# High and low values side by side in the second phase of a cross-attention kernel, with new orders of work

## The chip, the cores and the metric

The kernel runs on one core of one Trainium2 chip. A core has a matrix engine (TensorE, PE in the profile), a vector engine (VectorE, DVE), an activation engine (ScalarE, ACT), a general engine (GpSimd, POOL) and a queue engine that issues the transfers (SyncE, SP). The metric is the device time of one execution in microseconds (us); lower is better.

## The reference

Two cross-attention layers run one after the other on `x` (8 x 1024 x 512) with a short context `ctx_1024` (8 x 64 x 512), all float32, 16 heads of 32:

```python
# layer 0 (first phase)
q = (x @ Wq + bq);  k = (inp @ Wk + bk);  v = (inp @ Wv + bv)      # split in 16 heads
attn = softmax(einsum('bthd,bshd->bhts', q, k) / sqrt(32))
x = x + einsum('bhts,bshd->bthd', attn, v).reshape(b, t, 512) @ Wo + bo
h = gelu(x @ W1 + b1, approximate=True)                            # 512 -> 2048
x = x + (h @ W2 + b2)                                              # 2048 -> 512
# layer 1 (second phase)
Q = relu(queries @ Wq.T + bq);  K = relu(keys @ Wk.T + bk);  V = relu(values @ Wv.T + bv)
scores = where(key_mask == 0 or above the causal diagonal, NEG, Q K^T / sqrt(32))
out = (softmax(scores) * query_mask) @ V + queries
out = gamma * (out - mean) / (std + EPS) + beta                    # std with ddof=1
```

## The kernel before, in words

**Precision.** A product of two float32 matrices is made of three matmuls in the format float32r: each operand is split in a high part (a copy rounded to float32r) and a low part (the rest), and high x high, high x low and low x high are added up in PSUM. ACT makes the high parts, DVE or POOL the low ones by a subtraction.

**Tiles.** The 8192 tokens are 16 tiles of 512 (`NT` = 16); a tile is kept as four chunks of 128 channels (`C` = 4) by 512 tokens. A chunk holds four heads. Two tiles (`u` = 0 and 1, below the first and the second of a pair) are one batch of 1024 tokens. Tile numbers 0 to 15 are the attention of layer 0, 16 to 31 that of layer 1.

**Two phases.** W1 and W2 don't fit in SBUF with all the rest, so the MLP is done in two halves of 1024 hidden columns. In the first phase `body(0, a, m)` runs the layer-0 attention of tile `a` beside the first half of the MLP of tile `m` = `a` - 1. In the second phase `body(1, a, m)` runs the layer-1 attention of tile `a` beside the second half of the MLP of tile `m` = `a` + 1. `over_periods` calls the bodies; in the second phase 15 tiles (16 to 30) run beside an MLP, and tile 31 alone, in `closing`. Layer-0 attention of tile 0 runs in `opening`, beside the projections of the context to keys and values (`kv_group`). Tiles with `u` = 0 of the second phase apply a causal mask (DVE, lines 949 and 952).

**One tile.** The steps of the attention, per chunk `c`, are: `queries` (12 matmuls, then ACT and DVE or POOL split the result), `score` (12 matmuls of 256 columns), `shift` on DVE (row maximum, line 957, and subtraction, line 959), `exps` on ACT (line 625), `invert` on DVE (sum of the rows and reciprocal, lines 968 to 980), `normalise` on POOL (line 434), `turn` on PE (8 transposes, line 1382), `high_probs` on ACT (line 650) and `low_probs` on DVE (line 987), and `values` on PE (the probabilities times V). In the second phase ACT also copies the key mask into the score bank before each `score` (`preset`, line 633). The MLP steps `first` (12 matmuls, line 1283) and `then` (12 matmuls, line 1305) stand between them; `gelu` on ACT reads what `first` made, `low_hidden` on DVE (line 920) splits it, `add_mlp` on DVE (line 934 or 936) adds what `then` made.

**What sets the order.** Each engine runs its own list of instructions in the order in which `body` writes it, and the engines wait for each other by semaphores. Nothing is reordered at run time. An activation function whose table isn't loaded gets an `ACT_TABLE_LOAD` ahead of it; the compiler puts it there. In the second phase that happens twice in each tile: ahead of the first `exps` and ahead of `gelu(4)`.

**Values, two ways.** In the first phase V's high and low parts lie side by side in one 128-column block `v_cols`: for half `e` of a chunk, 64 columns hold the high parts and the other 64 the low parts. Two matmuls per half (with the high and the low probabilities), four per chunk, fill bank `acc[:, e]`: one half of its rows is the high sum, the other the low sum. ACT then copies the low rows to `o_part` (`low_parts`, line 660) and DVE adds the two (`values`, line 1005). Both banks of `acc` are taken by one chunk. In the second phase V's parts are in `v_hl`, apart, six matmuls per chunk add into the one bank `acc[:, c % 2]` (line 1400), and DVE adds it to the residual `x_res` (line 999).

## Time and profile before

| what | value |
| --- | --- |
| time, median of 3 runs | 2558.79 us (2552.41 to 2559.28) |
| the profiled execution | 2556.97 us, span 2555.2 us |
| instructions | 34124, of them 12232 matmuls |
| PE busy | 97% of the span |
| DVE, ACT, POOL busy | 55%, 47%, 37% |
| chain that ended last | PE 85%, DVE 7%, ACT 3%, issue 2% |
| HBM traffic | 110.25 MB read, 75.76 MB written, 73 GB/s |

The span is what the profile shows from the first to the last instruction; the execution's own time has 1.8 us beside it. A matmul's row of 0.39 us is its time from start to end; matmuls overlap in the pipeline, and the next of the same kind starts some 0.23 us behind. The chain is followed back from the last instruction: at each step to what released it.

### The profile page before, as it was taken

The numbers are of one execution on the slowest core, as the hardware profiler recorded it, in microseconds if no ns is written. First come the engines' busy times: TensorE is split into PE (matmuls) and PEld (weight loads), VectorE is DVE, ScalarE is ACT, GpSimd is POOL, SyncE is SP. The second block draws the span as 40 slices with busy tenths as digits, with TensorE's granted clock in tenths as the row PEclk, the third lists the DMA queues.
The fourth block names the chain that finished last, engine by engine and source line by source line (L and its number), as shares of the span: only waits on it lengthen the run. The fifth ranks groups of instructions, "written<-read, shape, count | busy, mean of one in ns | idle before, by whom it ended". The sixth has DMA issues, their size and how long they took to land.

```text
span 2555.2 us, 34124 instructions
## 1 busy us (share of the span) xinstructions
PE 2485.1 (97%) x12232; PEld 2076.9 (81%) x12232; DVE 1401.1 (55%) x2000; ACT 1213.1 (47%) x1766; POOL 952.5 (37%) x670
## 2 busy tenths in 40 slices
PE   8899999999999999999999999999999999999996
PEld 7688888888888888888878888888888888888885
DVE  6556554565545655456532656555565655556556
ACT  5544444444344443444433455445545554554554
POOL 5532222322323223232222244544444454444445
PEclk9899999999999999999999999999999999999998
DMA  6612222112221122210252111121211111121200
GB/s 228 214 29 72 87 87 82 29 61 86 86 82 40 50 86 86 82 56 34 71 167 93 50 57 35 57 68 66 74 66 59 37 63 55 66 74 66 75 17 34
DMA packets 150894, 187.12 MB, mean 73 GB/s; under 512 B 58032, under 2 KB 66480, under 8 KB 150832
## 3 DMA queue, kind: packets, MB, share of 16 engines
q1 hardware_dynamic: 150832, 186.30, 22.1%
q8 instruction: 38, 0.62, 0.1%
q14 instruction: 24, 0.20, 0.0%
HBM read 110.25 MB, written 75.76 MB: 73 GB/s over the span
## 4 chain that ended last, share of the span: by engine, by line
PE 85%; DVE 7%; ACT 3%; issue 2%; POOL 1%; DMA 1%; SPq 0%; DVEq 0%; ACTq 0%
PE mlp L1283 26%; PE mlp L1305 23%; PE acc L1332 12%; PE acc L1426 7%; PE turned L1382 4%; PE acc L1400 3%; DVE row_max L957 2%; PE scores L1364 2%; DVE probs L959 2%; PE scores L1368 2%; PE scores L1366 2%; PE acc L1408 1%; PE acc L1409 1%; PE acc L1439 1%; ACT g_full L686 1%
## 5 line engine op out<-in xcount | busy, mean ns | idle before, releaser
L434 POOL TENSOR_TENSOR probs<-probs,row_inv 128x1024 f32<-128x1024 f32 x126 | 240.1, 1905 | 747.5 <-DVE row_inv L980 531.7
L920 DVE TENSOR_TENSOR g_lo<-g_full,g_hi 128x512 fp32r<-128x512 f32 x256 | 212.3, 830 | 473.5 <-ACT g_hi L692 473.5
L686 ACT ACTIVATE g_full<-mlp,bias 128x512 f32<-128x512 f32 x256 | 176.1, 688 | 311.5 <-PE mlp L1283 311.3
L625 ACT ACTIVATE probs<-probs 128x1024 f32<-128x1024 f32 x126 | 133.5, 1060 | 355.5 <-DVE probs L959 355.5
L934 DVE TENSOR_TENSOR x_res<-mlp,x_res 128x512 f32<-128x512 f32 x192 | 132.2, 689 | 214.9 <-PE mlp L1305 214.5
L451 POOL TENSOR_TENSOR xo_lo<-x_res,xo_hi 128x512 fp32r<-128x512 f32 x64 | 82.7, 1293 | 347.7 <-ACT xo_hi L700 347.7
L1283 PE MATMUL mlp<-h_hi,w1b_hi 128*128 128x512 f32 x512 | 205.1, 401 | 5.6 <-DVE x_res L934 5.6
L1332 PE MATMUL acc<-xo_hi,wq_hi 128*128 128x512 f32 x512 | 201.3, 393 | 4.0 <-DVE k_lo L1129 2.8
L1305 PE MATMUL mlp<-g_hi,w2b_hi 128*128 128x512 f32 x512 | 203.9, 398 | 0.3
L1283 PE MATMUL mlp<-h_hi,w1a_hi 128*128 128x512 f32 x512 | 201.1, 393 | 2.7 <-ACT g_full L686 2.7
L1283 PE MATMUL mlp<-h_hi,w1a_lo 128*128 128x512 f32 x512 | 200.3, 391 | 0.0
L1305 PE MATMUL mlp<-g_hi,w2a_hi 128*128 128x512 f32 x512 | 199.8, 390 | 0.3
L1305 PE MATMUL mlp<-g_lo,w2b_hi 128*128 128x512 f32 x512 | 200.0, 391 | 0.0
L1305 PE MATMUL mlp<-g_hi,w2b_lo 128*128 128x512 f32 x512 | 200.0, 391 | 0.0
L1283 PE MATMUL mlp<-h_lo,w1a_hi 128*128 128x512 f32 x512 | 200.0, 391 | 0.0
L1283 PE MATMUL mlp<-h_hi,w1b_lo 128*128 128x512 f32 x512 | 199.9, 390 | 0.0
L1283 PE MATMUL mlp<-h_lo,w1b_hi 128*128 128x512 f32 x512 | 199.8, 390 | 0.0
L1332 PE MATMUL acc<-xo_lo,wq_hi 128*128 128x512 f32 x512 | 199.7, 390 | 0.0
L1305 PE MATMUL mlp<-g_lo,w2a_hi 128*128 128x512 f32 x512 | 199.6, 390 | 0.0
L1305 PE MATMUL mlp<-g_hi,w2a_lo 128*128 128x512 f32 x512 | 199.5, 390 | 0.0
L1332 PE MATMUL acc<-xo_hi,wq_lo 128*128 128x512 f32 x512 | 199.2, 389 | 0.0
L968 DVE TENSOR_REDUCE row_sum<-probs 128x16 f32<-128x1024 f32 x126 | 153.5, 1218 | 66.5 <-ACT probs L625 66.5
(183 smaller groups left out, 5974.9 us busy)
## 6 DMA issues: line engine op xcount, KB each, us to landing
x_in<-in_xT SPq DMA_DIRECT2D x16, 1024.0 KB, 7.1
x_res<-in_xT SPq DMA_DIRECT2D x16, 1024.0 KB, 12.4
x_hi_scratch<-h_hi SPq DMA_DIRECT2D x16, 1024.0 KB, 9.1
x_lo_scratch<-h_lo SPq DMA_DIRECT2D x16, 1024.0 KB, 11.1
y_scratch<-x_res SPq DMA_DIRECT2D x16, 1024.0 KB, 4.6
h_hi<-x_hi_scratch SPq DMA_DIRECT2D x16, 1024.0 KB, 5.2
h_lo<-x_lo_scratch SPq DMA_DIRECT2D x16, 1024.0 KB, 7.6
x_res<-y_scratch SPq DMA_DIRECT2D x16, 1024.0 KB, 5.2
```

The costliest lines, as they stand in the source:

```text
L434: pool.tensor_tensor(p3, p3, row_inv[:, c % 2].unsqueeze(2).to_broadcast([P, HEADS, S]), ALU.mult).then_inc(probs_ready, 1)
L451: pool.tensor_tensor(xo_lo[:, c], x_res[:, m.u, c], xo_hi[:, c], ALU.subtract).then_inc(x2_lo_made, 1)
L625: act.activation(probs_of(a, c), probs_of(a, c), ACT.Exp, scale=SCALE).then_inc(exp_made, 1)
L686: act.activation(g_full[:, j % 2], mlp[:, j % 2], ACT.Gelu_apprx_tanh, bias=b1[:, JH * second + j:JH * second + j + 1]).then_inc(gelu_made, 1)
L920: dve.tensor_tensor(g_lo[:, j % 4], g_full[:, j % 2], g_hi[:, j % 4], ALU.subtract).then_inc(g_lo_made, 1)
L934: dve.tensor_tensor(x, mlp[:, g % 2], x, ALU.add).then_inc(y_made, 1)
L968: dve.tensor_reduce(row_sum[:, c % 2], p3, AX_X, ALU.add).then_inc(sum_made, 1)
L1283: mm = pe.matmul(mlp[:, j % 2], w[:, j, c], x[:, c], start=(i == 0), stop=(i == 11))
L1305: mm = pe.matmul(mlp[:, g % 2], w[:, j, c * P:(c + 1) * P], x[:, jj], start=(i == 0), stop=(i == 11))
L1332: mm = pe.matmul(acc[:, c % 2], w[:, k, c * P:(c + 1) * P], x[:, k], start=(i == 0), stop=(i == 11))
L1382: mm = pe.transpose(turned[:, e, b * P:(b + 1) * P], probs_of(a, c)[:, at_col:at_col + P], ident[:])
L1426: mm = pe.matmul(acc[:, c % 2], w[:, k, c * P:(c + 1) * P], x[:, k], start=(i == 0), stop=(i == 11))
```

## The change

V's parts lie side by side in the second phase too. `v_hl` is gone, with the memset that cleared it between the phases, and the loads of V go to `v_cols` in both layers. `values` on PE is four matmuls per chunk in both phases; ACT copies the low rows of all chunks; on DVE the second phase has `add_banks` (two additions of 64 rows, from PSUM to `x_res`) and `add_parts` (one of 128 rows, both operands in SBUF). In the closing tile odd chunks use the two banks of `mlp` (`value_bank`).

Orders also change. On PE, in the first phase, `queries(2)` comes ahead of `score(1)`; in the second, `values(1)` goes behind `first(6)`. On ACT, in the second phase, `preset` for chunk 1 comes ahead of `exps(0)`, and `high_probs(0)` ahead of `queries(3)`. On DVE, in the first phase, `low_queries(2)` comes ahead of `shift(1)`; in the second, `add_mlp(3)` ahead of `shift(3)`. In the opening the last `low_values` of POOL come ahead of `low_kv(12)` and `(13)`, ACT and DVE take the attention's steps ahead of those of the context, and SP stores groups 10 and 11 of the context ahead of the loads of `x_in`, `tri` and `w2a_raw`.

The diff, cut to its core:

```diff
+        def value_bank(a, e, c):
+            return mlp[:, e] if closes(a) and c % 2 else acc[:, e]
...
@@ SP: opening, and body at the last tile of the first phase
+                for g in range(10, 12):
+                    store_kv(g)
                 sp.dma_start(x_in[:], x0_dram[:, :, columns(1)]).then_inc(x_loaded, 16)
...
-                for g in range(10, 13):
-                    store_kv(g)
+                store_kv(12)
...
-                            sp.wait_ge(v_rezeroed, 1)
-                            load_v(*following)
...
@@ POOL: opening
                 low_kv(11)
+                low_values(a, 2)
                 low_kv(12)
-                low_values(a, 2)
+                low_values(a, 3)
                 low_kv(13)
-                low_values(a, 3)
...
@@ ACT: body
+                preset_next(second, a, 0)
                 exps(a, 0)
-                preset_next(second, a, 0)
                 queries(second, a, 2)
                 exps(a, 1)
                 preset_next(second, a, 1)
+                high_probs(a, 0)
                 if second:
                     queries(second, a, 3)
-                high_probs(a, 0)
                 exps(a, 2)
...
                 gelu(second, m, 4)
-                if not second:
-                    low_parts(a, 0)
+                low_parts(a, 0)
                 gelu(second, m, 5)
...
                 gelu(second, m, 7)
+                low_parts(a, 2)
...
+                low_parts(a, 3)
                 x2_high(m, 0)
...
@@ ACT: opening
                 exps(a, 3)
+                low_parts(a, 0)
                 rectify(10)
-                low_parts(a, 0)
+                high_probs(a, 2)
                 values(a, 0)
                 rectify(11)
-                high_probs(a, 2)
                 high_kv(10, kv_masked, 3)
                 low_parts(a, 1)
+                high_probs(a, 3)
+                values(a, 1)
                 high_kv(11, kv_masked, 4)
-                values(a, 1)
-                high_kv(12, kv_masked, 5)
-                high_probs(a, 3)
                 low_parts(a, 2)
...
                 low_parts(a, 3)
+                high_kv(12, kv_masked, 5)
                 values(a, 3)
...
@@ DVE
+            def add_banks(a, c):
...
+                for e in range(2):
+                    rows, other = halves(e)
+                    dve.tensor_tensor(x[rows], value_bank(a, e, c)[rows], x[rows], ALU.add).then_inc(v_added, 1)
+
+            def add_parts(a, c):
...
+                dve.wait_ge(v_added, 2 * n + 2)
+                dve.wait_ge(o_part_made, 2 * n + 2)
+                dve.tensor_tensor(x, x, o_part[:, c % 2], ALU.add).then_inc(v_done, 1)
...
@@ DVE: opening
                 shift(False, a, 3)
+                invert(False, a, 3)
+                values(a, 0)
                 mask_keys(10)
-                invert(False, a, 3)
-                values(False, a, 0)
...
@@ PE: values
-                if second:
-                    if c < 2:
-                        pe.wait_ge(q_read, n + 3)
+                if c == 0:
+                    pe.wait_ge(q_read, n + 4)
+                elif closes(a):
+                    if c == 1:
+                        pe.wait_ge(shifted, 4 * a.n + 4)
                     else:
-                        pe.wait_ge(v_done, n - 4 * NT - 1)
...
+                        pe.wait_ge(v_added, 2 * n - 2)
+                        pe.wait_ge(o_part_made, 2 * n - 2)
                 else:
...
+                    pe.wait_ge(v_added, 2 * n)
+                    if second:
+                        pe.wait_ge(o_part_made, 2 * n)
+                for e in range(2):
+                    bank = value_bank(a, e, c)
+                    pe.matmul(bank, v_cols[:, c, e], pT_hi[:, c % 2, e], start=True, stop=False)
+                    mm = pe.matmul(bank, v_cols[:, c, e], pT_lo[:, c % 2, e], start=False, stop=True)
...
@@ PE: body, first phase, then both
+                    queries(second, a, 2)
                     score(second, a, 1)
-                    queries(second, a, 2)
...
+                turn(second, a, 2)
+                first(second, m, 6)
                 if second:
                     values(second, a, 1)
-                turn(second, a, 2)
-                first(second, m, 6)
                 turn(second, a, 3)
```

Where the order moves, as the programs' lists have it (engine's line, instruction, what it waits for).

ACT in a tile of the second phase, from the first `exps` on (`scores<-neg` is the preset, `probs<-probs` the exponential, `q_full` and `q_hi` are `queries`, `pT_hi` is `high_probs`). Before:

```order
L625 ACT_TABLE_LOAD
L625 ACTIVATE probs<-probs 128x1024 [waits shifted]
L633 ACTIVATE scores<-neg 128x1024 [waits neg_loaded,shifted]
L615 ACTIVATE q_full<-acc,bias 128x512 [waits q_lo_made,s_ready,q_ready]
L617 ACTIVATE q_hi<-q_full 128x512 [waits q_read]
```

and after:

```order
L627 ACTIVATE scores<-neg 128x1024 [waits neg_loaded,shifted]
L619 ACT_TABLE_LOAD
L619 ACTIVATE probs<-probs 128x1024 [waits shifted]
L609 ACTIVATE q_full<-acc,bias 128x512 [waits q_lo_made,s_ready,q_ready]
L611 ACTIVATE q_hi<-q_full 128x512 [waits q_read]
```

The preset has moved ahead of both the table load and the first exponential, and it waits for `shifted`, as the exponential does.

DVE in a tile of the first phase, behind the first reciprocal (`row_max` and the subtraction below it are `shift(1)`, `row_sum` and `row_inv` are `invert(1)`). Before:

```order
L957 TENSOR_REDUCE row_max<-scores 128x16 [waits t_ready,s_ready]
L959 TENSOR_TENSOR probs<-scores,row_max 128x1024 [waits max_made]
L912 SCALAR_TENSOR_TENSOR q_lo<-acc,bias,q_hi 128x512 [waits q_hi_made]
L968 TENSOR_REDUCE row_sum<-probs 128x16 [waits exp_made]
L980 RECIPROCAL row_inv<-row_sum 128x16 [waits probs_ready,sum_made]
```

and after:

```order
L909 SCALAR_TENSOR_TENSOR q_lo<-acc,bias,q_hi 128x512 [waits q_hi_made]
L954 TENSOR_REDUCE row_max<-scores 128x16 [waits t_ready,s_ready]
L956 TENSOR_TENSOR probs<-scores,row_max 128x1024 [waits max_made]
L965 TENSOR_REDUCE row_sum<-probs 128x16 [waits exp_made]
L977 RECIPROCAL row_inv<-row_sum 128x16 [waits probs_ready,sum_made]
```

The split of `queries(2)` stands ahead of `shift(1)`.

DVE in a tile of the second phase, from the second half of the MLP on, after the change (before, one row of 128x512 waiting for `v_ready` stood in place of each group of three):

```order
L917 TENSOR_TENSOR g_lo<-g_full,g_hi 128x512 [waits g_hi_made]
L1007 TENSOR_TENSOR x_res<-acc,x_res 64x512 [waits v_ready,sum_step]
L1007 TENSOR_TENSOR x_res<-acc,x_res 64x512
L917 TENSOR_TENSOR g_lo<-g_full,g_hi 128x512 [waits g_hi_made]
L984 TENSOR_TENSOR pT_lo<-turned,pT_hi 128x512 [waits pT_hi_made] x2
L1016 TENSOR_TENSOR x_res<-x_res,o_part 128x512 [waits o_part_made,v_added]
```

Each chunk's values take three DVE instructions in place of one, and the third waits for ACT's copies.

## Rows read from the trace of the kernel before

**Rows 1.** The page: busy time of each engine.

```profile
PE 2485.1 (97%) x12232; PEld 2076.9 (81%) x12232; DVE 1401.1 (55%) x2000; ACT 1213.1 (47%) x1766; POOL 952.5 (37%) x670
```

**Rows 2.** Windows: two neighbouring tiles: PE, PEld, DVE, ACT, POOL busy us; clock, DMA.

```profile
1470.20:1542.70 72.50, 72.50 (x370) 61.07 (x369) 40.01 (x63) 37.55 (x54) 34.25 (x25) 1.00 0.21 66
1542.70:1618.00 75.30, 72.81 (x370) 60.92 (x369) 43.33 (x71) 37.45 (x54) 34.06 (x25) 1.00 0.16 57
```

**Rows 3.** Waits of PE in 1400 to 2480: total, times, longest us.

```profile
PE scores L1364 <- ACT scores L633: 14.1, 16, 1.0
PE mlp L1283 <- DVE x_res L934: 5.6, 8, 0.7
```

**Rows 4.** Groups of instructions, PE: shapes, count, busy us, mean ns, idle before.

```profile
L1400 PE MATMUL acc<-pT_hi,v_hl 128*128 128x512 f32 x256 | 90.3, 394 | 3.9 <-DVE pT_lo L987 3.9
```

**Rows 5.** Chain that ended last, 2476 to 2481: start, us, what.

```profile
2476.00 1.37 PE acc L1400 x6
2478.24 2.75 PE mlp L1283 x12
```

**Rows 6.** Groups of instructions, ACT and DVE, columns as in rows 4.

```profile
L660 ACT ACTIVATE o_part<-acc 64x512 f32<-64x512 f32 x128 | 75.9, 593 | 21.3 <-PE acc L1409 19.0
L1005 DVE TENSOR_TENSOR o_full<-acc,o_part 64x512 f32<-64x512 f32 x128 | 88.0, 687 | 27.6 <-ACT o_part L660 23.9 <-POOL xo_lo L439 1.7
L999 DVE TENSOR_TENSOR x_res<-acc,x_res 128x512 f32<-128x512 f32 x64 | 43.7, 682 | 11.2 <-PE acc L1400 11.2
```

**Rows 7.** Timeline, second tile of a pair: start, us, engine, what, idle before.

```profile
2075.38 1.28 ACT L625 ACT_TABLE_LOAD   x1
2078.66 1.06 ACT L625 ACTIVATE probs<-probs 128x1024 f32<-128x1024 f32 x1 [1.99 <-DVE probs L959]
2079.63 1.01 ACT L633 ACTIVATE scores<-neg 128x1024 f32<-128x1024 f32 x1
2081.64 1.91 POOL L434 TENSOR_TENSOR probs<-probs,row_inv 128x1024 f32<-128x1024 f32 x1 [2.89 <-DVE row_inv L977]
2085.04 1.04 PE L1382 MATMUL turned<-ident,probs 128*128 128x128 f32 x8
```

**Rows 8.** Timeline, first tile of a pair, columns as in rows 7.

```profile
2006.39 0.36 PE L1364 MATMUL scores<-k_hl,q_hi 128*128 128x256 f32 x1 [0.84 <-ACT scores L633]
2007.24 1.91 POOL L434 TENSOR_TENSOR probs<-probs,row_inv 128x1024 f32<-128x1024 f32 x1 [3.81 <-DVE row_inv L977]
2010.66 1.04 PE L1382 MATMUL turned<-ident,probs 128*128 128x128 f32 x8
2023.18 0.36 PE L1364 MATMUL scores<-k_hl,q_hi 128*128 128x256 f32 x1 [0.95 <-ACT scores L633]
2030.10 1.28 ACT L686 ACT_TABLE_LOAD   x1
2031.39 0.69 ACT L686 ACTIVATE g_full<-mlp,bias 128x512 f32<-128x512 f32 x1
```

**Rows 9.** Timeline, a tile of the first phase.

```profile
684.32 0.39 PE L1364 MATMUL scores<-k_hl,q_hi 128*128 128x256 f32 x1 [0.39 <-DVE probs L959]
686.90 1.18 DVE L957 TENSOR_REDUCE row_max<-scores 128x16 f32<-128x1024 f32 x1
698.13 0.75 DVE L912 SCALAR_TENSOR_TENSOR q_lo<-acc,bias,q_hi 128x512 fp32r<-128x512 f32 x1 [1.70 <-ACT q_hi L619]
699.92 0.36 PE L1364 MATMUL scores<-k_hl,q_hi 128*128 128x256 f32 x1
```

**Rows 10.** Waits of PE in 0 to 160.

```profile
PE acc L1408 <- DVE o_full L1005: 11.3, 2, 6.8
```

**Rows 11.** Timeline of the opening, ACT and POOL.

```profile
84.60 0.63 ACT L810 ACTIVATE kv_hi<-kv_full 128x512 fp32r<-128x512 f32 x1 [7.91 <-DMA k_scratch<-kv_lo]
108.21 7.73 POOL L429 TENSOR_TENSOR xo_lo<-x_in,xo_hi 128x512 fp32r<-128x512 f32 x4
```

**Rows 12.** Timeline of the closing tile, DVE.

```profile
2541.59 0.69 DVE L999 TENSOR_TENSOR x_res<-acc,x_res 128x512 f32<-128x512 f32 x1 [1.16 <-PE acc L1400]
```

More of the change, by code:

```diff
@@ L363, in body @@
                         following = next_keys(second, a)
-                        if following is not None and not (a.fixed and a.n == NT - 1):
+                        if following is not None:
                             sp.wait_ge(v_ready, 4 * a.n + 4)
@@ L488, in body @@
                             low_hidden_in(a, c)
-                        if a.fixed and a.n == NT - 1:
-                            pool.memset(v_hl[:].bitcast(F32), 0.0).then_inc(v_rezeroed, 1)
-                        else:
+                        if not (a.fixed and a.n == NT - 1):
                             split_x(a.n + 1)
@@ L659, in low_parts @@
                     rows, other = halves(e)
-                    act.activation(o_part[rows, c % 2], acc[other, e], ACT.Copy).then_inc(o_part_made, 1)
+                    act.activation(o_part[rows, c % 2], value_bank(a, e, c)[other], ACT.Copy).then_inc(o_part_made, 1)
             def values(a, c):
@@ L755, in body @@
                 gelu(second, m, 6)
[L756 to L757 removed]
+                low_parts(a, 1)
                 high_probs(a, 3)
                 gelu(second, m, 7)
+                low_parts(a, 2)
                 if not second:
[L761 removed]
                     if a is None:
@@ L988, in low_probs, with values @@
                                       ALU.subtract).then_inc(pT_lo_made, 1)
-            def values(second, a, c):
+            def values(a, c):
+                if a is None:
+                    return
+                n = 4 * a.n + c
+                wait(dve, o_lo_made, n - 1)
+                for e in range(2):
+                    rows, other = halves(e)
+                    dve.wait_ge(o_part_made, 2 * n + e + 1)
+                    dve.tensor_tensor(o_full[rows, c % 2], acc[rows, e], o_part[rows, c % 2], ALU.add).then_inc(v_added, 1)
+            def add_banks(a, c):
                 if a is None:
@@ L994, in values @@
                 x = x_res[:, a.u, c]
[L995 to L1005 removed]
+                if c == 0:
+                    dve.wait_ge(sum_step, 3 * (a.n - NT) + 3)
+                dve.wait_ge(v_ready, n + 1)
+                for e in range(2):
+                    rows, other = halves(e)
+                    dve.tensor_tensor(x[rows], value_bank(a, e, c)[rows], x[rows], ALU.add).then_inc(v_added, 1)
+            def add_parts(a, c):
+                if a is None:
+                    return
+                n = 4 * a.n + c
+                x = x_res[:, a.u, c]
+                dve.wait_ge(v_added, 2 * n + 2)
+                dve.wait_ge(o_part_made, 2 * n + 2)
+                dve.tensor_tensor(x, x, o_part[:, c % 2], ALU.add).then_inc(v_done, 1)
             def add_attention(a, c):
@@ L1075, in body @@
                 invert(second, a, 0)
-                shift(second, a, 1)
                 if not second:
                     low_queries(a, 2)
+                shift(second, a, 1)
                 invert(second, a, 1)
@@ L1087, in body @@
                 low_probs(a, 1)
+                if second:
+                    add_mlp(second, m, 3)
                 shift(second, a, 3)
-                add_mlp(second, m, 3)
+                if not second:
+                    add_mlp(second, m, 3)
                 invert(second, a, 3)
@@ L1093, in body @@
                 low_hidden(m, 4)
-                values(second, a, 0)
-                low_hidden(m, 5)
-                if second:
-                    values(second, a, 1)
-                low_probs(a, 2)
-                low_hidden(m, 6)
-                if not second:
-                    values(second, a, 1)
-                low_probs(a, 3)
-                low_hidden(m, 7)
-                if not second:
-                    values(second, a, 2)
+                if not second:
+                    values(a, 0)
+                    low_hidden(m, 5)
+                    low_probs(a, 2)
+                    low_hidden(m, 6)
+                    values(a, 1)
+                    low_probs(a, 3)
+                    low_hidden(m, 7)
+                    values(a, 2)
                     add_mlp(second, m, 4)
-                    values(second, a, 3)
+                    values(a, 3)
                     add_mlp(second, m, 5)
@@ L1115, in body @@
                     return
-                values(second, a, 2)
+                add_banks(a, 0)
+                low_hidden(m, 5)
+                low_probs(a, 2)
+                add_parts(a, 0)
+                low_hidden(m, 6)
+                add_banks(a, 1)
+                low_probs(a, 3)
+                add_parts(a, 1)
+                low_hidden(m, 7)
+                add_banks(a, 2)
+                add_parts(a, 2)
                 add_mlp(second, m, 4)
-                values(second, a, 3)
+                add_banks(a, 3)
+                add_parts(a, 3)
                 add_mlp(second, m, 5)
```

70 lines of the change are left out of this document (25 added, 45 removed).

## The prediction

> **What bounds the kernel now.** I read the page first, then the waits of TensorE, then the timeline of one tile in each phase. TensorE is busy for 2485.1 of 2555.2 us [rows 1]; the reader is to see in the page that all else has about half of its time free. By stages it isn't even: a second tile of a pair in the second phase takes 72.5 us with no gap on TensorE, the first tile beside it 75.3 us [rows 2], and what it has more is three waits: 14.1 us in 16 waits for the key-mask preset and 5.6 us in 8 for `add_mlp(3)` [rows 3]. So work taken off TensorE shortens a tile, as long as no chain through the other engines is late in its place. Those chains have little slack at some points, and this is what the sum turns on.
>
> **Fewer matmuls in the second phase.** 64 chunks had six matmuls, 256 of them with the high and 128 with the low probabilities [rows 4]; they keep four. Six take 1.37 us of the chain and twelve of the MLP 2.75 [rows 5], so one is worth 0.228 us, not its 0.39 us from start to end. Two less in each of four chunks are 1.83 us per tile, 27.4 us over the 15 tiles that run beside an MLP.
>
> **What is added beside it.** Per chunk ACT gets two copies of 64 rows at 0.593 us, DVE two half additions at 0.687 and one of 128 rows in place of one at 0.682 us [rows 6]: 4.7 us on ACT, 5.5 us on DVE per tile, beside 37.6 and 40.0 us of 72.5 [rows 2]. That is hidden as a sum. But both banks now belong to one chunk, so `values(1)` to `values(3)` and the first `turn_out` each wait for copies and additions of the chunk before. Between them on TensorE lie 6.3 us or more, 3.6, 2.7 and 2.7 us. I followed DVE's new list with the durations of the rows: `values(1)` and `values(3)` come within 0.1 us of their additions, `values(2)` and `turn_out(0)` have some 0.3 to 0.5 us. In a first tile ACT's copy of chunk 0 (1.2 us) also stands ahead of `gelu(5)` and `high_probs(2)`, and `low_probs(2)` gates `turn(3)`. I take 0.1 us per tile for a second tile; the first one is below.
>
> **The preset ahead of the exponential.** Today the table load runs in ACT's idle time, 2075.38 to 2076.66, and the exponential starts at 2078.66 when the subtraction is done [rows 7]. After the change the order is preset, load, exponential, and the preset itself waits for that subtraction. The exponential starts 1.01 + 1.28 = 2.29 us later. Behind it are the row sums, the reciprocal, `normalise` and `turn(0)`, with nothing between them to absorb it. In a second tile `normalise` ends at 2083.55 now and at 2085.84 then; `turn(0)` stands at 2085.04 [rows 7]: a new wait of 0.8 to 1.0 us, where there was none. In a first tile the preset comes 1 us earlier, which ends the wait of 0.84 us at `score(1)`; but `normalise` moves from 2009.15 to 2011.44 while `turn(0)` comes due at 2010.66 - 1.0 = 2009.66 [rows 8], a wait of 1.8 us. The late `shift(1)` and `low_probs(0)` bring `shift(2)` and the preset for chunk 3 to the same instant as now, so `score(3)` starts at 2023.18 as before [rows 8]: the wait removed is only moved.
>
> The trace has gelu starting 0.01 us behind the end of its 1.28 us load [rows 8]. The Trainium skill ("ScalarE: Activation LUTs", What ACT_TABLE_LOAD costs) puts a switch at about 2.66 us, the load plus a drain of 1.38. By the page the new order would cost some 1.4 us more in each of 15 tiles; this trace shows no such drain.
>
> **`add_mlp(3)` ahead of `shift(3)`.** `then(3)` ends before `score(3)`, so the addition is no longer late and the wait of 0.70 us at `first(5)` goes, 8 times. But `shift(3)` starts 0.7 us later on DVE, then the exponential, the second load (1.28 us) and `gelu(4)`: it reads its bank until 2032.08 now [rows 8], 2032.7 then, and `first(6)`, due at 2031.9 with the shorter list, waits for it 0.9 us. Behind that, `turn(3)` waits 0.9 us for `low_probs(2)`, so `first(7)` starts where it did.
>
> Sum of a second tile: -1.83 + 0.8 (`turn(0)`, what isn't caught up) + 0.1 = about -1.0; I get -1.2 from walking the list and take -1.1. A first tile: up to `first(7)` nothing is won, then two chunks of 0.46 us: -0.95. Seven of the one and eight of the other: -15.3 us. The ends: all 27.4 us plus the waits of 19.7 us [rows 3], -47; and a full DVE pair of 1.37 us at two handovers of each tile on top of my sum, +26.
>
> **First phase: `queries(2)` ahead of `score(1)`.** The wait of 0.39 us at `score(1)` for the subtraction [rows 9] goes. But `score(1)` now ends 2.2 us later (2.75 us of `queries(2)`, less that wait and its restart), and `shift(1)`, which has 0.9 us of other work ahead of it today, starts at 688.2 instead of 686.90. From there to the end of `low_queries(3)` the engines hand over without a gap (subtraction, exponential, sums, addition, `low_probs(0)`, `shift(2)`, exponential, `queries(3)`): 698.88 - 686.90 = 11.98 us [rows 9]. It ends at 700.2, and `score(3)`, which stands at 699.92 now [rows 9], waits for it: 0.35 us later than today. 15 tiles: +5 us. Ends: the same order with 1 us more slack would bring -8 (15 times 0.39 and the restart), one more such chain +15.
>
> **The opening.** TensorE waits 11.3 us in two pieces for the values of tile 0 [rows 10], the longer because ACT sits 7.91 us at `high_kv(12)` until the store of group 10 has landed behind 3 large loads [rows 11]. The new order takes the copies and `high_probs(3)` ahead of it and the store ahead of the loads. What is late next is POOL's chain, w1's low parts, then the x split, 7.73 us [rows 11], for which the first MLP tile's `queries(0)` waits; it is earlier by what `high_w1(1)` and `low_kv(13)` are earlier, 9 to 10 us. I take -9; from 0 (a store lands late all the same) to -12.
>
> **Between the phases and at the end.** The memset (1.8 us on POOL) and the loads of V behind it hide nothing and delay nothing that I can find: 0. In tile 31 no MLP covers the chain: the last addition ends at 2542.28 [rows 12] and becomes three, the row sums of chunk 3 stand behind the additions of chunk 0, and ACT's copies stand between: +2 us, from 0 to +4.
>
> **Sum.** 2557.0 (the profiled execution, 1.8 us beside its span) - 15.3 + 5 - 9 + 2 = 2539.7. The median lies 1.8 us above that execution, so 2541.5 on the medians; I say 2540.
>
> **Rivals.** (1) *The matrix engine alone counts*: the chains have 2 us more slack than I read. Then -47 in the second phase, -8 in the first, -9 + 2: 2495. For it: 97% busy. Against: the starts in rows 7 and 8 leave 1.5 us where 2.3 are added. 10%. (2) *Only the first phase is misread*: there the new order wins its 0.4 us and the restart: 2540 - 13 = 2527. A hop shorter by 0.4 us does it. 20%. (3) *The opening gives nothing*, since stores and loads share the same transfer engines and POOL's list is as long as before: 2549. 13%. (4) *Slower: the handover of the banks.* DVE's pair of additions, behind `low_probs` and `low_hidden`, is late at two of the four handovers by its own 1.37 us: 15 x 2.74 = +41, 2581. From 1.2 us per tile on it makes the kernel slower than before. For it: two handovers have no slack by my own list; against: ACT's copies are ready by then. 8%. (5) *A switch of tables between two activations costs as much again as its row*, 1.28 us, now that no idle time lies around it: 15 x 1.28 = +19, 2559, no change. The drain of the Trainium skill's page would be this one; the 0.01 us speaks against it. 4%. (6) *As worked out*: 45%.
>
> **Chances.** A measurement tells some 0.3% (7.7 us) from no change. Faster holds (6), (1), (2) and most of (3): 0.84. Within 0.3%: the rest of (3), (5) and the upper edge of (6): 0.09. Slower: 0.07. The likeliest case has its own range of 2530 to 2550; to hold 8 in 10 it goes from 2515 to 2554.
>
> **What would show it.** 256 matmuls on the values of the second phase, 128 fewer; PE waits at `turned` (line of `turn`) for POOL's `probs`, 15 times, 1 us and 1.8 us; the waits for `add_mlp` gone; in the first phase 15 waits of about 1 us at `scores` for `q_lo` in place of the 0.39; the opening's first MLP some 9 us earlier; tiles of 71.4 and 74.3 us. Wrong if the waits at `turned` are absent or if new ones stand at the value matmuls for DVE's additions.

## The result, and the profile after

The changed kernel takes 2551.75 us in the median of 9 runs (2550.20 to 2552.56), the kernel before 2558.25 beside it (2552.41 to 2559.28). The ratio is 0.9977, with a 95% interval of 0.9968 to 0.9986: 6 us less. The prediction said 2540.

The first row is the page's, as [rows 1]: 128 matmuls fewer and 20.8 us less on PE; DVE has 93 us more, ACT 75. The next two are windows of two neighbouring tiles, a first and a second tile of a pair, columns as in [rows 2]. Then PE's waits in 1400 to 2480, as [rows 3].

```profile
PE 2464.3 (97%) x12104; PEld 2052.0 (80%) x12104; DVE 1493.9 (59%) x2128; ACT 1287.7 (50%) x1894; POOL 953.4 (37%) x669
```

```profile
1973.96:2049.09 75.13, 71.79 (x361) 59.25 (x360) 48.68 (x78) 42.10 (x62) 34.06 (x24) 1.00 0.16 57
2049.09:2120.99 71.90, 71.01 (x362) 59.42 (x361) 45.38 (x70) 42.32 (x62) 34.11 (x24) 1.00 0.21 66
```

```profile
PE turned L1408 <- POOL probs L430: 20.5, 15, 1.9
PE acc L1432 <- issue: 5.1, 8, 0.6
PE mlp L1309 <- ACT g_full L680: 4.4, 8, 0.6
PE turned L1408 <- DVE pT_lo L984: 2.1, 8, 0.3
```

The waits of [rows 3] are gone, 19.7 us, and 32.1 us of others stand in their place. PE is idle for 3.3 us of a first tile now (75.13 less 71.79). Beside the neighbouring tiles of before, of 75.33 and 72.49 us, the first is 0.2 us shorter and the second 0.6. The chain that ended last was 85% PE before; now it is

```profile
PE 51%; issue 20%; POOL 16%; DVE 9%; ACT 3%; DMA 1%; POOLq 0%; SPq 0%; DVEq 0%; ACTq 0%
```

The two traces laid side by side, stage by stage. The marks, read from the timeline, are the stall inside `queries(0)` of tile 1, `first(0)` of the MLP of tile 15 (which no attention covers), `first(0)` of the MLP of tile 17, beside which attention starts again, and the stall inside `queries(0)` of the closing tile:

| stretch | before, us | after, us | difference | predicted |
| --- | --- | --- | --- | --- |
| opening, to `queries(0)` of tile 1 | 116.00 | 112.43 | -3.6 | -9 |
| first phase | 1180.97 | 1184.07 | +3.1 | +5 |
| between the phases | 93.38 | 88.81 | -4.6 | 0 |
| second phase, 15 tiles | 1112.45 | 1107.40 | -5.0 | -15.3 |
| closing tile and end | 52.4 | 57.3 | +4.9 | +2 |

The differences add up to the 5.2 us between the spans (2555.2 and 2550.0). In the opening after's execution was already some 2.3 us late at 55 us, ahead of anything that was changed: its first `queries` start 0.7 us later (22.90 us against 22.17), and behind PE's wait of 4.10 us there (2.81 before) the granted clock over the next 6 us was 0.72, against 1.00 before.

Timelines of after, columns as in [rows 7]. A second tile first, the step that [rows 7] show of before; then the start of `turn(0)` in a first tile:

```profile
2071.22 1.03 ACT L627 ACTIVATE scores<-neg 128x1024 f32<-128x1024 f32 x1 [3.29 <-DVE probs L956]
2072.26 1.28 ACT L619 ACT_TABLE_LOAD   x1
2073.56 1.06 ACT L619 ACTIVATE probs<-probs 128x1024 f32<-128x1024 f32 x1
2076.53 1.90 POOL L430 TENSOR_TENSOR probs<-probs,row_inv 128x1024 f32<-128x1024 f32 x1 [5.24 <-DVE row_inv L974]
2078.49 0.76 PE L1408 MATMUL turned<-ident,probs 128*128 128x128 f32 x5 [0.88 <-POOL probs L430]
...
2004.57 0.63 PE L1408 MATMUL turned<-ident,probs 128*128 128x128 f32 x4 [1.87 <-POOL probs L430]
```

The load now stands behind the preset, between `shift(0)` and the exponential, and `turn(0)` waits 0.88 and 1.87 us. Next, the part of the first tile behind `exps(3)`, where the forecast expected one wait and found room elsewhere:

```profile
2025.24 1.91 POOL L430 TENSOR_TENSOR probs<-probs,row_inv 128x1024 f32<-128x1024 f32 x1 [4.05 <-DVE row_inv L974]
2025.46 0.50 PE L1309 MATMUL mlp<-h_hi,w1b_hi 128*128 128x512 f32 x1 [0.59 <-ACT g_full L680]
2026.10 1.58 DVE L917 TENSOR_TENSOR g_lo<-g_full,g_hi 128x512 fp32r<-128x512 f32 x1 [0.95 <-ACT g_hi L686]
2027.61 1.40 DVE L1007 TENSOR_TENSOR x_res<-acc,x_res 64x512 f32<-64x512 f32 x2
2029.04 0.69 DVE L917 TENSOR_TENSOR g_lo<-g_full,g_hi 128x512 fp32r<-128x512 f32 x1
2029.12 0.47 PE L1432 MATMUL acc<-pT_hi,v_cols 128*128 128x512 f32 x1 [0.64 <-issue]
2030.51 1.25 PE L1408 MATMUL turned<-ident,probs 128*128 128x128 f32 x8 [0.24 <-DVE pT_lo L984]
```

`low_hidden(4)` takes 1.58 us, though the same subtraction takes 0.69 us at 2029.04. It ends 0.53 us behind POOL's `normalise(3)` (2027.15), which began before it. `add_banks(0)` starts only then, and PE's `values(1)` waits 0.64 us for it and starts 0.11 us behind the end of the second sum (2029.01); the profile saw no releaser and calls this wait "issue". The trace of before had the same long row, and nothing hung on it there:

```profile
2031.91 1.91 POOL L434 TENSOR_TENSOR probs<-probs,row_inv 128x1024 f32<-128x1024 f32 x1 [3.45 <-DVE row_inv L977]
2032.78 1.58 DVE L920 TENSOR_TENSOR g_lo<-g_full,g_hi 128x512 fp32r<-128x512 f32 x1 [0.95 <-ACT g_hi L692]
```

### The profile page after: what moved, and what is told of

Its sections match the earlier page's. It is cut to its first block, busy times and chain, and to the rows that moved or that the text cites. A ratio compares the mean times of both kernels' runs of the same rounds, so it can differ in the third digit from the quotient of the medians.

```text
span 2550.0 us, 34311 instructions
## 1 busy us (share of the span) xinstructions
PE 2464.3 (97%) x12104; PEld 2052.0 (80%) x12104; DVE 1493.9 (59%) x2128; ACT 1287.7 (50%) x1894; POOL 953.4 (37%) x669
## 4 chain that ended last, share of the span: by engine, by line
PE 51%; issue 20%; POOL 16%; DVE 9%; ACT 3%; DMA 1%; POOLq 0%; SPq 0%; DVEq 0%; ACTq 0%
PE mlp L1309 17%; PE mlp L1331 13%; PE acc L1450 7%; PE acc L1358 6%; POOL probs L430 3%; POOL out_sb L465 2%; POOL q_lo L443 2%; POOL xo_lo L447 2%; POOL out_sb L467 2%; DVE row_max L954 2%; DVE probs L956 2%; PE acc L1432 2%; PE turned L1408 2%; PE acc L1433 1%; DVE pT_lo L984 1%
## 6 DMA issues: line engine op xcount, KB each, us to landing
x_lo_scratch<-h_lo SPq DMA_DIRECT2D x16, 1024.0 KB, 11.3
```

## The experiments

Each was timed in 4 to 12 executions beside the kernel before. A difference from the changed kernel is given as the difference of the two ratios to before, times 2557 us; each ratio has an interval of about 0.13% (3 us) either way. So a difference of 2 to 4 us (`pool_waits`, `banks_early`, `first_back`, `v_late`) is not clear of the intervals by the times alone, and what is said of it rests on the rows. "Theory A" and "rival B" are those of the expectation above each result. Lines of other kernels are shifted by a few.

### The long subtraction: DVE beside POOL

`pool_waits` adds one wait on POOL:

```diff
+                    if m is not None:
+                        pool.wait_ge(g_lo_made, 8 * m.n + 5)
                     normalise(a, 3)
```

> The changed kernel with one wait more: in the second phase GpSimd's normalise(3) waits until VectorE's low_hidden(4) is done. Theory A (VectorE's tensor_tensor with both operands in SBUF stands still while GpSimd's tensor_tensor runs, and needs some 0.55 us behind its end): low_hidden(4) takes 0.69 us instead of 1.58, normalise(3) starts about 1.5 us later, add_banks(0) runs 0.9 earlier and TensorE's wait of 0.64 us at values(1) in the first tile of a pair goes. turn(3) is then held by the low parts of chunk 2, which ScalarE's order keeps within 0.4 us of where they are, so the tile wins 0.2 to 0.4 us and the whole 2 to 4 us: 2548 to 2550. Rival B (the subtraction at this place is slow for its operands, whatever GpSimd does): low_hidden(4) stays at 1.58 us, values(1) still waits, 2551 to 2554.

2547.96 us, ratio 0.9966 (0.9953 to 0.9979), 2.8 us less than the changed kernel. DVE's and POOL's rows in the same place of a first tile, and PE's waits:

```profile
2021.21 0.69 DVE L919 TENSOR_TENSOR g_lo<-g_full,g_hi 128x512 fp32r<-128x512 f32 x1 [0.95 <-ACT g_hi L688]
2021.98 1.91 POOL L430 TENSOR_TENSOR probs<-probs,row_inv 128x1024 f32<-128x1024 f32 x1 [5.68 <-DVE g_lo L919]
```

```profile
PE turned L1410 <- POOL probs L430: 20.5, 15, 1.9
PE turned L1410 <- DVE pT_lo L986: 6.5, 8, 0.9
```

The same operands, the same place, and 0.69 us instead of 1.58 once POOL's multiplication isn't beside it: theory A. A first tile takes 74.79 us here, against 75.13. The wait at `values(1)` is gone, and most of it is back at `turn(3)` (2.1 to 6.5 us), which waits for `low_probs(2)`.

`banks_early` moves `add_banks(a, 0)` between `shift(3)` and `invert(3)`.

> The changed kernel with VectorE's add_banks(0) of the second phase between shift(3) and invert(3) instead of behind low_hidden(4). Its bank is full by then, and its other operand is read from PSUM. Theory A: low_hidden(4) still takes 1.5 us or more, because normalise(3) still runs beside it, but nothing of TensorE's hangs on it: the 0.64 us at values(1) goes, invert(3) ends 0.3 us later. Gain as with the added wait on GpSimd, 2 to 4 us in all (2548 to 2550), with turn(3) waiting for chunk 2's low parts up to 0.9 us. Rival C (what holds values(1) is ScalarE's copy of chunk 0's part, not the sums): the wait stays at 0.6 and the time at 2551 to 2553.

2546.44 us, ratio 0.9962 (0.9949 to 0.9975), 3.8 less. `low_hidden(4)` took 1.81 us, and PE's wait at `values(1)` was gone, with 6.6 us at `turn(3)`: a long row that nothing hangs on costs nothing.

`probs_early` adds to that `high_probs(2)` ahead of `gelu(5)` on ACT and `low_probs(2)` ahead of `low_hidden(5)` on DVE:

```diff
                 low_parts(a, 0)
+                if second:
+                    high_probs(a, 2)
                 gelu(second, m, 5)
```

> As the kernel with add_banks(0) between shift(3) and invert(3), and besides high_probs(2) ahead of gelu(5) on ScalarE and low_probs(2) ahead of low_hidden(5) on VectorE in the second phase. If the rest of the missing gain of the second phase is the chain of ScalarE from exps(3) to high_probs(2), which holds turn(3), both waits there (0.64 and 0.24 to 0.34 in the first tile, 0.16 and 0.13 in the second) go: 0.9 and 0.3 us a tile, 15 times half of their sum 1.2, some 8 us: 2543 to 2546. If the waits come back at first(7) or at then(4), which take the outputs of gelu(5) to gelu(7), the time stays within 2 us of the kernel before this one in the list.

2539.50 us, ratio 0.9933 (0.9921 to 0.9945), 11 us less than the changed kernel and more than the 8 expected. The waits at `values(1)` and `turn(3)` are both gone, and a first and a second tile take 73.88 and 71.52 us, against 75.13 and 71.90:

```profile
PE turned L1411 <- POOL probs L430: 20.5, 15, 1.9
PE mlp L1312 <- ACT g_full L680: 3.9, 8, 0.6
```

### The preset, the exponential and the table load

`exp_first` swaps `exps(a, 0)` back ahead of `preset_next(second, a, 0)`.

> The changed kernel with exps(0) again ahead of the preset of chunk 1's scores on ScalarE (in both phases' code, presets are made in the second phase alone). Theory A (what the new order costs is the table load of 1.28 us and the preset of 1.01 in the way of the first exponentials): TensorE's 15 waits at turn(0), 1.87 and 0.88 us, go, the one of 0.84 us at score(1) of a pair's first tile comes back: 1.9 us a pair, 14 us, 2537. Rival B (the wait is only put off): the one of 0.95 us at score(3) of the first tile comes back too, which the kernel before had there, and 0.9 us of the gain goes with it: 1.0 us a pair, 7 us, 2544. Rival C: turn(0) is held by something else as well, and the time stays at 2550.

2533.34 us, ratio 0.9910 (0.9897 to 0.9924): 17 us less, beyond theory A's 14. The 15 waits at `turn(0)` are gone, `score(1)` waits again, `score(3)` does not (rival B falls):

```profile
PE scores L1390 <- ACT scores L627: 6.6, 8, 0.8
...
PE mlp L1309 <- ACT g_full L680: 2.6, 8, 0.4
```

20.5 us gone, 6.6 come and 1.8 gone at `first(6)` are 15.7; each wait also costs PE some 0.1 us at its next start.

`load_early` keeps the new order and loads the table in ACT's idle time:

```diff
+                if second and a is not None:
+                    act.activation(persist["exp_slot"][:], persist["bias"][:, 0:1], ACT.Exp)
                 preset_next(second, a, 0)
                 exps(a, 0)
```

> The changed kernel with an exponential of one column (128x1, into a slot that nothing reads) on ScalarE ahead of the preset of chunk 1, so that the table is loaded while the engine waits for shift(0); the preset stays ahead of exps(0). Theory A (the 1.28 us of the load are most of what the new order costs): the load leaves the row of exps(0), TensorE's waits at turn(0) fall from 1.87 to 0.6 us and from 0.88 to none: 1.28 x 8 and 0.88 x 7, 16 us, 2535. Rival B (the preset of 1.01 us is what holds turn(0), the load was hidden): the time stays at 2551.

2529.92 us (4 executions), ratio 0.9898 (0.9883 to 0.9914): 20 us less, where 16 were expected. ACT's timeline of a second tile, and PE's waits at `turned`:

```profile
2051.51 1.28 ACT L729 ACT_TABLE_LOAD   x1
2052.80 0.20 ACT L729 ACTIVATE exp_slot<-bias 128x1 f32<-128x1 f32 x1
2054.77 1.03 ACT L627 ACTIVATE scores<-neg 128x1024 f32<-128x1024 f32 x1 [1.77 <-DVE probs L958]
2055.74 1.04 ACT L619 ACTIVATE probs<-probs 128x1024 f32<-128x1024 f32 x1
...
PE turned L1410 <- POOL probs L430: 3.3, 8, 0.5
```

So the preset ahead of the exponential is not bad in itself: with the load out of the way it is at least as good as the old order (2529.92 us against 2533.34 of `exp_first`, with intervals that overlap). What the new order cost was the load. An operation of 0.20 us buys 1.28 us on the path, 15 times.

`preset_before` makes that one swap in the kernel before.

> The kernel before with one line moved: the preset of chunk 1 ahead of exps(0). Theory A (this order costs what undoing it gave in the changed kernel, whatever the form of the values): 2556 plus 17, 2573. Rival B (in the kernel before, the waits of 0.95 us at score(3) and of 0.70 at first(5) in a pair's first tile take up part of the delay): 1.0 a pair plus 0.9, some 15 us less 1.6 x 7: 2560 to 2566.

2574.08 us, ratio 1.0068 (1.0054 to 1.0082): 17 us more, theory A. The cost does not depend on the form of the values.

### Which orders the side-by-side values need

`v_only` has the side-by-side values with the old orders; on DVE `add_parts(0)` and `add_banks(1)` also stand ahead of `low_probs(2)`, and `add_parts(1)` ahead of `low_probs(3)`.

> Side by side values in the second phase and little else: the order of the kernel before in the opening, in the first phase and in the second (exps(0) ahead of the preset, high_probs(0) behind queries(3), shift(3) ahead of add_mlp(3), values(1) ahead of turn(2)); the closing tile is the changed one's. If the new orders of the second phase cost more than they bring, the saved 1.83 us a tile less the hand-over from values(0) to values(1), which now is one tile operation later and waits for VectorE and ScalarE: the kernel before less 27, plus up to 1.5 us a tile (23) and 3 for the closing: 2533 to 2556, most likely near 2545. If values(1) right behind first(5) stands for its banks as long as the two matmuls saved, no gain: 2556.

2611.98 us, ratio 1.0218 (1.0204 to 1.0232), 56 us more than before and outside what was expected:

```profile
PE acc L1428 <- DVE x_res L1006: 43.5, 14, 3.1
```

With `values(1)` one MLP step behind `values(0)`, PE waits 3.1 us in 14 of 15 tiles for the sums of the chunk before, and its clock falls to half ten times in that stretch. The mistake in the expectation was to bound the wait by DVE's pair of sums alone (1.4 us). They stand behind `low_hidden(4)`, which waits for ACT's second table load and `gelu(4)`, and which POOL holds up. `shift_back` below keeps `values(1)` behind `first(6)`, has most of the other old orders of the second phase, and takes 65 us less (the opening and the first phase, 4.9 and -2.6 us, and the orders on DVE differ too). So with `add_banks(0)` behind `low_hidden(4)` the saving of the matmuls depends on that place of `values(1)`; whether an earlier `add_banks(0)` would free the old place wasn't tried.

`shift_back` is `exp_first` with `shift(3)` ahead of `add_mlp(3)` and `high_probs(0)` behind `queries(3)`, as before.

> The changed kernel with exps(0) ahead of the preset (2533 by itself), and with shift(3) ahead of add_mlp(3) on VectorE and high_probs(0) behind queries(3) on ScalarE in the second phase, as in the kernel before. Theory A (these two orders took the waits of 0.95 us at score(3) and 0.70 at the fourth first of a pair's first tile away): both come back, 8 x 0.95 + 8 x 0.70 = 13 us, 2546, less what first(6) then does not wait (0.4 x 8): 2543. Rival B (the waits went because values(1) is later, the two orders do nothing): 2533 to 2534.

2546.78 us, ratio 0.9965 (0.9951 to 0.9978), 14 us more than `exp_first`, as theory A had it: both old waits are back, the second now in all 15 tiles.

```profile
PE scores L1387 <- ACT scores L627: 13.9, 16, 0.9
PE mlp L1306 <- DVE x_res L931: 10.6, 15, 1.2
```

### First phase, opening, boundary, closing

`first_back` has the first phase's old order (`score(1)` ahead of `queries(2)`, `shift(1)` ahead of `low_queries(2)`).

> The changed kernel with the first phase's order as before the change: score(1) ahead of queries(2) on TensorE and shift(1) ahead of low_queries(2) on VectorE. The 15 waits of 0.50 to 0.60 us at score(3) for low_queries(3) go and 0.39 us at score(1) comes back: 0.23 us a tile, 3.4 us in all, 2548.3. Rival: the tile's length is set by ScalarE and not by that wait, and the order makes no difference, 2551 to 2553.

2549.03 us, ratio 0.9967 (0.9955 to 0.9979), 2.6 us less. PE's waits in 160 to 1300, first of after and then of this kernel:

```profile
PE scores L1390 <- DVE q_lo L909: 8.2, 14, 0.6
```

```profile
PE scores L1390 <- DVE probs L956: 5.4, 14, 0.4
```

`opening_back` has the opening's old orders on all engines.

> The changed kernel with the opening's orders of the kernel before on all engines. The traces of the two kernels say that the new opening is worth 5.9 us, after 2.3 us of late transfers are taken out: 2557 here. The prediction had 9: 2560. If the opening gives nothing of its own and the difference of the two traces was in the transfers alone, the time stays at 2551 to 2552.

2555.95 us, ratio 0.9996 (0.9987 to 1.0006): the new opening is worth 4.9 us, not 9. Two of its eleven executions took 4988.66 and 10865.20 us; the ratio leaves them out, and nothing here explains them. Its waits after the change:

```profile
PE acc L1432 <- DVE o_full L995: 3.2, 1, 3.2
PE acc L1450 <- DVE x_res L1025: 2.7, 1, 2.7
PE acc L1450 <- POOL xo_lo L435: 1.8, 1, 1.8
```

Against the 11.3 us of [rows 10], 7.7 us are left, in three places. The 2.7 us come from DVE, which waits at `low_kv(14)`, ahead of `add_attention`, for a store; the 1.8 us from POOL's `low_values(3)`, begun while DVE's large subtraction ran. In the lines, `kv_hi` and `kv_lo` are `high_kv` and `low_kv`, `xo_lo` is `low_values`:

```profile
93.31 0.63 ACT L803 ACTIVATE kv_hi<-kv_full 128x512 fp32r<-128x512 f32 x1 [5.04 <-DMA v_scratch<-kv_lo]
93.97 1.42 DVE L1172 TENSOR_TENSOR kv_lo<-kv_full,kv_hi 128x512 fp32r<-128x512 f32 x1 [4.00 <-ACT kv_hi L803]
...
85.31 3.25 DVE L1224 TENSOR_TENSOR w1a_lo<-w1a_raw,w1a_hi 128x2048 fp32r<-128x2048 f32 x1
86.37 3.32 POOL L435 TENSOR_TENSOR xo_lo<-o_full,xo_hi 128x512 fp32r<-128x512 f32 x1
```

`v_late` puts the first V loads of the second phase behind the weight loads on SP, where they were before:

```diff
-                        if following is not None:
+                        if following is not None and not (a.fixed and a.n == NT - 1):
...
                             sp.dma_start(wq1_raw[:], ...)
+                            load_v(*following)
```

> The changed kernel with the 8 loads of the second phase's first values again behind the weight loads of SyncE at the boundary of the phases, where the kernel before had them. Theory A (the 8.7 us that SyncE needs to issue them put off the key mask's load, on which ScalarE stands, and with it gelu(0) and TensorE's first(2)): ScalarE's wait for the mask ends some 3.4 us later, TensorE waits 2.7 us at the third first of the second weights' first tile, with 1.7 more for the clock behind it: plus 4.4, 2555 to 2556. Rival B (the two traces differ there by the memset on GpSimd or by chance): no such wait, 2551 to 2552.

2552.94 us, ratio 0.9988 (0.9980 to 0.9997), 2.8 us more, where 4.4 were expected. The wait of the kernel before is back, at 1.75 us instead of 2.70 and without the fall of the clock. Before, then `v_late`:

```profile
1322.18 1.03 ACT L633 ACTIVATE scores<-neg 128x1024 f32<-128x1024 f32 x1 [12.77 <-DMA neg<-neg_scratch]
1327.46 0.50 PE L1283 MATMUL mlp<-h_hi,w1a_hi 128*128 128x512 f32 x1 [2.70 <-ACT g_full L686]
```

```profile
1319.23 1.03 ACT L628 ACTIVATE scores<-neg 128x1024 f32<-128x1024 f32 x1 [11.82 <-DMA neg<-neg_scratch]
1324.52 0.50 PE L1310 MATMUL mlp<-h_hi,w1a_hi 128*128 128x512 f32 x1 [1.75 <-ACT g_full L681]
```

SP's queue is the cause: eight small loads of V, which took it 8.71 us to issue in the trace of before, stood ahead of the mask's load, for which ACT waits with `gelu(4)` of tile 15 behind it, and TensorE's `first(6)` waits for that (not `gelu(0)` and `first(2)`, as the expectation named them). The memset's own part wasn't tried.

`closing_early` moves `standardise` of the tile before ahead of `exps(3)` and POOL's `affine` operations between its `normalise` ones, in `closing`.

> The changed kernel with the closing tile's standardise of the tile before ahead of exps(3) on ScalarE, where that engine has nothing to do, and GpSimd's affine operations between its normalise operations, so that they are done before the last sums. Theory A (GpSimd's affine operations hold up VectorE's sums of two operands in SBUF): the three add_parts of 0.93, 1.33 and 1.42 us take 0.69 each, high_probs(2) starts 1 us earlier on ScalarE, and the closing tile is 2 to 3.5 us shorter: 2548 to 2549. Rival: the halved clock of TensorE in its last waits is what costs there, and under 1 us is won.

2550.80 us, ratio 0.9977 (0.9968 to 0.9986): nothing won, against theory A. The two late sums did fall from 1.33 and 1.42 us to 0.69 each, and PE's last wait from 4.38 to 2.23; the two early ones rose from 0.69 and 0.93 us to 1.14 and 1.10, beside the `affine` operations that now stand there. But from `queries(0)` to the end it took 57.9 us against 57.3. Some 1.3 us were lost ahead of anything that was moved, 18.28 us from `queries(0)` to `turn(0)` against 17.03, with a granted clock of 0.72 in 2494 to 2500 against 1.00 in the same stretch of after. Behind that, the granted clock in the windows row of this kernel for 2512 to 2537 was 0.52, against 0.73 in the same stretch of after (2515.5 to 2540.5):

```profile
2512.00:2537.00 25.00, 17.03 (x56) 12.71 (x56) 20.79 (x31) 13.87 (x23) 15.83 (x11) 0.52 0.11 42
```

So in this trace what was won on DVE was lost on a matrix engine at half its clock. That is read from one execution of each kernel; whether the closing would be shorter with that clock full is open.

### The parts together

`best1`: `probs_early`, `first_back`, `exp_first` and `closing_early` together, and in the opening `low_kv(14)` behind `add_attention` and `high_kv(14)` behind `hidden_in`.

> The side-by-side values with what the runs so far speak for: add_banks(0) ahead of invert(3), high_probs(2) and low_probs(2) early, the first phase's order of the kernel before, exps(0) ahead of the preset, the closing's early affine, and in the opening the low half of group 14 and its high half behind add_attention and hidden_in. If the parts add up (2551 - 9 - 3.4 - 7 to 14 - 2.5 - 2): 2520 to 2527. If the second phase's waits come back elsewhere (score(3), first(6)), 2530 to 2535.

2515.18 us, ratio 0.9841 (0.9828 to 0.9855). The parts add up: 11 + 2.6 + 17 from 2551 are 2520, and the opening gave most of the rest: it is 3.0 us shorter in the traces (`queries(0)` of tile 1 at 109.45 us against 112.43), and its wait of 2.7 us at `x_res` is gone. Where the last 2 us come from isn't shown. `best2` and `best3` each try to end the waits left at `score(1)`: by a preset on DVE, and by the early load with the preset first.

```diff
+            def preset_first(a):
+                dve.wait_ge(shifted, 4 * a.n + 1)
+                dve.wait_ge(neg_loaded, 16 * (a.half - 7))
+                dve.tensor_copy(scores[:]..., neg[:]...to_broadcast([P, HEADS, S])).then_inc(neg_preset, 1)
```

> As the combined kernel of 2515, but chunk 1's preset is made by VectorE behind shift(0), beside ScalarE's exps(0), and add_mlp(0) moves behind shift(1). Theory: the 8 waits of 0.84 us at score(1) of a pair's first tile go and nothing else waits longer: 6.6 us less, 2508 to 2509. Rival: VectorE's copy of 1.0 to 1.3 us into PSUM puts invert(0) and shift(1) off, turn(0) or score(2) waits, and the time is 2512 to 2518.

> The combined kernel of 2515 with the order of the changed kernel (preset ahead of exps(0)) and the one-column exponential ahead of it, instead of exps(0) first. If the early load's gain (21 us alone against 17 for exps(0) first) holds beside the other parts: 8 waits of 0.84 us at score(1) go and 8 of 0.5 at turn(0) come, 2.7 us less, 2511 to 2513. If the parts cover each other (turn(0) bound by normalise(0), which the early add_banks(0) does not touch), 2515 to 2517.

2512.22 us, ratio 0.9823 (0.9810 to 0.9837), and 2513.69 us, ratio 0.9834 (0.9821 to 0.9848). In `best2` the 6.6 us at `score(1)` are down to

```profile
PE scores L1407 <- DVE scores L967: 1.2, 6, 0.2
```

but the median moved 3.0 us (4.6 by the ratios), less than the 6.6 expected, and its closing tile ran at half clock for longer (24 us in a row from 2471.8; the longest stretch in `best1` is 7). All three are within each other's intervals and 35 to 39 us faster than the changed kernel.

## Why the prediction was right or wrong

**Fewer matmuls**: right in count, 128 fewer (12232 to 12104). But the four `values` of a second tile take 3.88 us from the start of the first matmul of each to the next group, against 5.45: 1.57 less, not 1.83. The rest lies at the handovers, up to 0.16 us between `values(1)` and `turn(3)` and 0.1 at `values(3)`.

**The preset ahead of the exponential**: right. The forecast waits of 1.8 and 0.8 to 1.0 us are 1.87 and 0.88, in all 15 tiles, `score(1)` no longer waits, and `score(3)`, put by the timeline at 2023.18, comes at 2016.02 + 7.25 (the tile starts that much earlier) = 2023.27. The drain of about 1.38 us that the Trainium skill counts with a load ("ScalarE: Activation LUTs", What ACT_TABLE_LOAD costs) did not show: 0.01 us lie between the preset and the load, 0.02 between the load and the exponential, and rival 5 falls. What the forecast did not do was ask where else the load could stand.

**`add_mlp(3)` first**: right. Its wait is gone, `first(6)` waits 0.59 us (forecast 0.9), and `shift_back` gave 14 us for undoing this and the order of `high_probs(0)`.

**The handovers of the banks: the step that failed.** The forecast followed DVE's list with 0.69 us for each subtraction, and so had `values(1)` within 0.1 us of its sums. The sign of being wrong that it named, waits at the value matmuls for DVE's additions, is there 8 times, 5.1 us. In a first tile `low_hidden(4)` takes 1.58 us, `values(1)` waits 0.64, and `first(7)` starts 0.45 us later than the forecast's "where it did". The row of 1.58 us was in the trace of before, at the very place, under a group mean of 0.83 us that hid it. `pool_waits` showed the cause. `turn(3)` then waits 0.24 us behind it, where 0.9 were forecast.

Together with a loss of some 0.1 us at each new wait and handover, a first tile won 0.2 us instead of 0.95 and a second 0.6 instead of 1.1, and in one first tile the clock halved behind the wait of 1.90 us, for another 1.2 us. The tiles take 75.13 and 71.90 us, where 74.3 and 71.4 were forecast. So -15.3 became -5.0, the largest part of the miss. Of these 10.3 us the long row is 8 x 0.45 = 3.6 and the clock 1.2; the small losses are the rest. A second tile shows them: -1.57 for the matmuls, +0.88 for the wait at `turn(0)` and +0.1 are -0.59, while the forecast's own terms, -1.83, +0.8 and +0.1, add up to -0.93, and it took -1.1. What makes each of the small losses isn't shown.

**First phase**: right in kind. The waits are at `score(3)` for `low_queries(3)`, 0.50 to 0.60 us where about 1 us was forecast, and the 0.39 us are gone; 0.21 us net per tile where 0.35 was forecast; +5 was 3.1 in the trace and 2.6 in the run.

**The opening**: the term was mis-sized. -9 was -4.9 by `opening_back`. The sum took POOL's chain as the next limit; there were two more, the store of group 12 ahead of `high_kv(14)`, on which DVE waits ahead of `add_attention`, and POOL's own `low_values(3)`, 3.32 us for what takes 1.29 elsewhere.

**Between the phases**: "delay nothing that I can find" was wrong, by -4.6. PE's wait of 2.70 us there stood in the trace, outside the window from which the waits were read.

**The closing tile**: +4.9 instead of +2. PE's waits at `values(1)` to `values(3)` and at `turn_out(0)` went from 0.65, 1.63, 1.63 and 0.78 us to 1.14, 3.10, 1.41 and 4.38; the sums of two SBUF operands took 0.93, 1.33 and 1.42 us beside POOL's `affine`; and the last 16 transposes ran at half clock.

**The rivals.** None of the faster ones held: (1) fell with the waits, (2) with `first_back`. (3), no gain in the opening, gives the time best, 2549, for another reason. (4), the slower one, named the right mechanism: under the new orders it stopped at 0.64 us, and in `v_only` it is 3.1 us a tile, with a time far above before's.

## What to carry to other kernels

Before an order is changed on the engine that loads function tables, find where the load will stand: a one-column activation ahead of the wait puts it into idle time. When a chain is walked with durations from a trace, take the row of that very place, not the group's mean, and look at what POOL does beside each VectorE operation whose two operands are both in SBUF. Read the waits of the whole span, and check what a bank's next user needs before counting the matmuls saved.

## What the runs showed of the hardware

**VectorE stands still beside GpSimd.** A subtraction of 128x512 with both operands in SBUF takes 0.69 us alone; begun while a GpSimd `tensor_tensor` ran, it took 1.58 and 1.81 us and ended 0.53 to 0.54 us behind GpSimd's end. Operations with one operand in PSUM weren't touched: in `pool_waits` the two sums of `add_banks(0)` take 1.40 us beside POOL's row of 2021.98, as they do elsewhere. It goes the other way too: `low_values(3)` of the opening ends 1.13 us behind the large subtraction of VectorE that had begun before it (88.56). The Trainium skill ("SBUF — State Buffer", SBUF: two separate sides) states this as an exclusive lock on a port pair that both engines use, taken by a VectorE operation with two SBUF inputs for its whole length against a GpSimd operation that reads SBUF. The trace agrees in what it shows, with 0.53 us left of 0.69 behind the release.

**The matrix engine's clock.** Windows of after: the wait of 1.90 us of one first tile, and the 3.4 us behind it.

```profile
1560.70:1562.40 1.70, 0.06 (x1) 0.09 (x2) 1.63 (x3) 0.00 (x0) 1.70 (x2) 1.00 0.00 0
1562.40:1565.80 3.40, 3.40 (x14) 2.92 (x15) 2.28 (x2) 2.24 (x3) 0.90 (x1) 0.57 0.00 0
```

The granted clock fell from 2.4 to 1.2 GHz behind that wait and cost 1.2 us (that tile took 76.38 us, the other first tiles at most 75.14); behind the others of about 1.87 us in this trace it did not fall, behind none of the 0.88 us ones of after, and behind 10 of the 14 waits of 3.1 us of `v_only` it did. A wait of this length costs more than it shows, and not each time.
